# Splitting a projection evenly or not: all of the Bm products in slot 6, a chunk's final sum moved into the next body, and the carry of a scan in its own column

## The diff under test

- `scan`: the scanned tiles get a ninth column per row of the batch, which stands first. ScalarE copies the last value of the scan before into it (`carry`, slot 5, ahead of `square`). The two VectorE instructions that added the carry to the first column are gone, and the scan runs over 576 elements where it ran over 512.
- `from_inp(project, 1)`, six matmuls, moves from slot 7 of TensorE's body to slot 6, next to the other six.
- `finish`, a chunk's final sum on VectorE, moves from slot 7 to slot 2 of the next body, ahead of `residual`; `residual` waits for it, as it overwrites the x1 that `finish` reads.
- The end of body 0: `ternary(1)` moves from between `rest_all` and `rest_low` of the second chunk to slot 1 of body 1; the scan of the third chunk moves from the end of body 0 to slot 0 of body 1, and that body's `norm_stats` and `norm_mean` move to its slot 2; ten idle matmuls stand ahead of `from_rest` in body 0 where six stood.

```diff
-        cx2 = sb("cx2", [P, K, B, T])
-        keep = sb("keep", [P, K, B, T])
-        r = sb("r", [P, K, B, T])
+        cx2 = sb("cx2", [P, K, B, T + 1])
+        keep = sb("keep", [P, K, B, T + 1])
+        r = sb("r", [P, K, B, T + 1])
...
-        TERNARY_AT = {(0, 4): 0, (0, 6): 2, (0, 7): 1, (1, 3): 3, (1, 5): 4, (2, 0): 5, (2, 1): 6, (2, 3): 7}
+        TERNARY_AT = {(0, 4): 0, (0, 6): 2, (1, 1): 1, (1, 3): 3, (1, 5): 4, (2, 0): 5, (2, 1): 6, (2, 3): 7}
...
+            nc.gpsimd.memset(cx2[:, :, :, 0], 0.0)
...
+            def carry(q):
+                act.wait_ge(r_set, upto(q))
+                nc.scalar.copy(cx2[:, :, :, 0], r[:, :, :, T]).then_inc(r_carried, 1)
+
...
-                nc.scalar.activation(cx2[:, :, :, :], cx[:, q[1] % 2, :, :, :], ACT.Square).then_inc(squared, 1)
+                nc.scalar.activation(cx2[:, :, :, 1:T + 1], cx[:, q[1] % 2, :, :, :], ACT.Square).then_inc(squared, 1)
...
                         if norm:
+                            carry(project)
                             square(norm)
...
                 dve.wait_ge(squared, upto(q))
                 if exists(plus(q, -1)):
-                    for k in range(K):
-                        last = nc.vector.scalar_tensor_tensor(
-                            out=cx2[:, k, :, 0], in0=r[:, k, :, T - 1], scalar=cols[:, C_DECAY + k:C_DECAY + k + 1],
-                            in1=cx2[:, k, :, 0], op0=ALU.mult, op1=ALU.add)
-                    last.then_inc(r_first, 1)
-                    dve.wait_ge(r_first, upto(plus(q, -1)))
+                    dve.wait_ge(r_carried, upto(plus(q, -1)))
...
                 dve.wait_ge(bo_added[par], landed(q))
+                if exists(plus(q, -2)):
+                    dve.wait_ge(y_set, upto(plus(q, -2)))
                 dve.wait_ge(att_sum, upto(q))
...
                 rest_all(NEXT_CHUNK)
-                ternary(1)
                 rest_low(NEXT_CHUNK)
-                scan(THIRD)
...
                     if j == 0:
-                        if norm:
+                        if norm and peeled != 1:
                             norm_stats(norm)
                         if attend:
                             state_low(attend)
-                        if norm:
+                        if norm and peeled != 1:
                             norm_mean(norm)
+                        if peeled == 1:
+                            scan(project)
...
                             ret_low(project)
+                        if exists(plus(c, -3)):
+                            finish(plus(c, -3))
                         if attend:
                             residual(attend)
+                        if peeled == 1:
+                            norm_stats(norm)
+                            norm_mean(norm)
...
-                        if ffn:
+                        if ffn and peeled == NC - 1:
                             finish(ffn)
...
-            WARM = {"start": 26, "ret": 20, "top": 8, "bm": 8, "rest": 6}
+            WARM = {"start": 26, "ret": 20, "top": 8, "bm": 8, "rest": 6, "first_rest": 10}
...
                 from_inp(NEXT_CHUNK, 1)
-                keep_warm(WARM_STEP)
+                keep_warm(WARM["first_rest"])
                 from_rest(NEXT_CHUNK)
...
                         if j == 6:
                             from_inp(project, 0)
+                            from_inp(project, 1)
                         if j == 7:
-                            from_inp(project, 1)
                             from_rest(project)
```

More of the change, by code:

```diff
@@ L147, in build @@
         stats1, mean1, vare1, rstd1, xh1_set = (sem(n) for n in ("stats1", "mean1", "vare1", "rstd1", "xh1_set"))
-        squared, r_first, r_set = sem("squared"), sem("r_first"), sem("r_set")
+        squared, r_carried, r_set = sem("squared"), sem("r_carried"), sem("r_set")
         xh1_t = sem("xh1_t")
@@ L473, in _ @@
             scaled_high(a_hi, WA, S_A)
+            carry((0, 0))
             square((0, 1))
@@ L517, in first @@
                 rest_high(NEXT_CHUNK)
+                carry(NEXT_CHUNK)
                 square(THIRD)
@@ L616, in retain @@
                                         ret_ps[:, :].rearrange("p (k t b) -> p k t b", k=K, t=T),
-                                        r[:, :, :, :].rearrange("p k b t -> p k t b"), ALU.mult).then_inc(ret_set, 1)
+                                        r[:, :, :, 1:T + 1].rearrange("p k b t -> p k t b"), ALU.mult).then_inc(ret_set, 1)
             def ret_low(q):
@@ L783, in _ @@
             for k in range(K):
-                last = nc.vector.tensor_scalar(keep[:, k, :, 1:T], keep[:, k, :, 1:T],
+                last = nc.vector.tensor_scalar(keep[:, k, :, 1:T + 1], keep[:, k, :, 1:T + 1],
                                                cols[:, C_DECAY + k:C_DECAY + k + 1], None, ALU.add)
```

## The computation

```python
def step(carry, xs):                      # one position, for all 32 rows of the batch
    r, state = carry
    qt, kt, vt = xs                       # qt: layer-normed x; kt = vt: the context
    r = decay * r + kt * vt
    retained = (qt * r).reshape(B, D)
    inp = retained @ Wi.T + bi
    gate = jax.nn.sigmoid(inp @ Wg.T + bg)
    blended = gate * state + (1.0 - gate) * inp
    state = jnp.tanh(blended @ A.T + inp @ Bm.T)
    out = state @ Wo.T + bo
    return ((r, state), out)
...
x = x + jnp.tanh(g_xattn[0]) * out_of_all_steps
h = jax.nn.relu(jnp.einsum('bsd,fd->bsf', layernorm(x), Wq1) + b1)
out = jnp.einsum('bsf,df->bsd', h, Wq2) + b2
x = x + jnp.tanh(g_ffn[0]) * out
```

## Where the time went without the edit

| | |
|---|---|
| time, median of 3 runs | 333.91 us (333.72 to 334.59) |
| the profiled execution: its own time, its span | 334.08 us, 332.0 us |
| PE busy | 310.6 us (94%) |
| DVE busy | 292.4 us (88%) |
| ACT busy | 223.4 us (67%) |
| PE idle before a step, waiting for `m_hi` (L1015) | 9.1 us, 18 times |
| DVE idle before `inp_lo` (L626), waiting for ACT | 9.9 us, 14 times |
| the scan on DVE (L606), 128x512, from 120 to 260 us | 1224 ns each |

### Profiler output for the unedited kernel

How to read it: one execution, slowest core, us unless ns; L and a number is a source line. 1 busy time by engine, 2 the same in 40 slices (tenths; PEclk the granted TensorE clock), 3 DMA queues, 4 the chain that set the end, 5 groups by cost and what they waited for, 6 DMA issues and landing times. The chain is left out here.

```text
span 332.0 us, 10139 instructions
## 1 busy us (share of the span) xinstructions
PE 310.6 (94%) x3817; PEld 280.8 (85%) x3817; DVE 292.4 (88%) x872; ACT 223.4 (67%) x515; POOL 74.3 (22%) x110
## 2 busy tenths in 40 slices
PE   7889797999999999999999999999999999999995
PEld 5678676898989898998989898989989898998784
DVE  4899788999898999989898989989898989897763
ACT  4675446675759586775758586767757585856694
POOL 2021123122131213131131222131311312141230
PEclk9999989999999999999999999999999999999999
DMA  7903413317152443416160534324171515152321
GB/s 255 405 10 95 96 34 60 70 34 160 34 110 82 67 128 47 114 42 147 32 158 32 95 95 63 126 35 123 35 155 32 95 32 95 35 76 54 65 33 63
DMA packets 19399, 29.16 MB, mean 88 GB/s; under 512 B 1840, under 2 KB 10288, under 8 KB 19120
## 3 DMA queue, kind: packets, MB, share of 16 engines
q0 software_dynamic: 8720, 8.39, 17.7%
q1 hardware_dynamic: 10224, 19.93, 17.6%
q10 hardware_dynamic: 432, 0.53, 0.4%
HBM read 16.26 MB, written 4.19 MB: 62 GB/s over the span
## 5 line engine op out<-in xcount | busy, mean ns | idle before, releaser
L440 ACT ACTIVATE state<-pre_ps,sc 128x64 f32<-128x64 f32 x128 | 40.0, 312 | 79.6 <-PE pre_ps L1021 77.7
L430 ACT ACTIVATE hid<-hid_ps,b_s 128x256 f32<-128x256 f32 x120 | 50.2, 470 | 11.2 <-PE hid_ps L1060 9.8
L1072 PE MATMUL y_ps<-w_q,h_lo 128*128 128x256 bf16 x240 | 55.5, 272 | 0.0
L1060 PE MATMUL hid_ps<-xt_hi,w_q 128*128 128x256 f16 x240 | 55.5, 272 | 0.0
L1060 PE MATMUL hid_ps<-xt_lo,w_q 128*128 128x256 f16 x240 | 55.5, 272 | 0.0
L1072 PE MATMUL y_ps<-w_q,h_hi 128*128 128x256 bf16 x240 | 55.5, 272 | 0.0
L1015 PE MATMUL pre_ps<-m_hi,a_hi 128*128 128x32 f16 x508 | 42.6, 178 | 9.2 <-DVE m_hi L654 9.1
L1015 PEld LDWEIGHTS pre_ps<-m_hi,a_hi 128*128 128x128 f16 x508 | 33.9, 96 | 16.7 <-DVE m_hi L654 13.2
L703 DVE TENSOR_TENSOR h_lo<-hid,h_hi 128x512 f16<-128x512 f32 x60 | 41.1, 686 | 3.1 <-ACT h_hi L436 1.4
L1015 PE MATMUL pre_ps<-m_hi,a_lo 128*128 128x32 f16 x508 | 41.5, 176 | 0.0
L436 ACT CAST h_hi<-hid 128x512 f16<-128x512 f32 x60 | 37.1, 619 | 1.9
(11 more groups left out here) (176 smaller groups left out, 916.9 us busy)
## 6 DMA issues: line engine op xcount, KB each, us to landing
x_norm<-x_in SPq DMA_DIRECT2D x16, 256.0 KB, 2.8
cx<-ctx_in SPq DMA_DIRECT2D x16, 256.0 KB, 3.0
x_res<-x_in SPq DMA_DIRECT2D x16, 256.0 KB, 2.7
x_res<-bo_g POOLq DMA_DIRECT2D x16, 256.0 KB, 4.8
x<-b_g POOLq DMA_DIRECT2D x15, 256.0 KB, 3.9
y_out<-y SPq DMA_DIRECT2D x15, 256.0 KB, 2.0
w_raw<-w_in SPq DMA_DIRECT2D x2, 1024.0 KB, 9.1
wsq<-wsq_in SPq DMA_DIRECT2D x3, 256.0 KB, 5.9
```

Source lines behind the costliest of these rows:

```text
L430: last = nc.scalar.activation(hid[:, p % 2, u, :], hid_ps[p % 2][:, u * N:(u + 1) * N], ACT.Relu, bias=b1_s[:, 2 * p + u:2 * p + u + 1], s ...
L440: nc.scalar.activation(state[:, q[1] % 2, :, step_cols(j)], pre_ps[q[1] % 2][:, :].rearrange("p (k n) -> p k n", k=K)[:, :, step_cols(j)], ...
L1060: last = nc.tensor.matmul(hid_ps[p % 2][:, u * N:(u + 1) * N], w1_q[:, k, cut], v[:, par, k, :], start=n == 0, stop=n == len(terms) - 1)
L1072: last = nc.tensor.matmul(y_ps[:, t * D:(t + 1) * D], h[:, f, t * P:(t + 1) * P], w2_q[:, f, :], start=f == 0 and t == 0 and h is h_hi, st ...
```

## On the chip

Change in run time: -2.6%.

The changed kernel takes 325.53 us (median of 4 runs, 324.80 to 325.96), the kernel before 334.25 us (median of 4 runs, 333.72 to 334.76): a ratio of 0.9737 with a 95% interval from 0.9712 to 0.9762, by which the change takes 8.8 us off. The profiled execution took 325.5 us, and its span is 322.6 us where it was 332.0.

The account below looks back on a forecast made before the run. The prediction took TensorE to bound the middle of the kernel, waiting for `m_hi`. 14 bodies at 0.58 us give 8.1 us, the end of body 0 1.5 us: 333.9 - 9.6 = 324.3 us, range 321.5 to 329.5.

Parts of the forecast that it names:

- The end of body 0: VectorE stood 1.83 us before a 0.75 us ternary piece; of these 2.6 us, 1.5 us counted as won.
- they fill it, and slot 7 gets shorter by as much: TensorE ahead of step 7: six moved matmuls, 0.7 us, fill the 0.65 us hole and shorten slot 7 equally.
- What VectorE loses with the carry: VectorE ahead of `m_hi`: two instructions of 0.46 us go, the scan grows 0.15 us, so `m_hi` comes 0.3 us earlier.
- `m_hi` will not be late: Step 7's new earlier start: `m_hi` comes 0.3 us earlier on VectorE, so TensorE need not wait for it.
- The sum in slot 2: The 0.74 us sum goes ahead of slot 4, where VectorE idles 0.76 us, so the loop takes it in.
- The size a body: Each of 14 bodies wins 0.58 us, a little less than the 0.65 us hole, 8.1 us in all.
- The way to the other side: The sum in slot 2 makes `m_hi` late for steps 3 and 4: 337 us; chance of slower by over 0.3%, 0.04.

Follow-up runs that it names:

- the reorder alone: The kernel before with the six from_inp(project, 1) matmuls in slot 6 and nothing else of the change: 334.55 us against 334.38, ratio 1.0003.
- the first four kernels: Kernel before with only the six matmuls moved, 334.55 us; changed kernel with matmuls moved back, 327.76, sum left in slot 7, 326.43, or no carry column, 331.06.

## Review

### Why the prediction was right in its time and wrong in its reason

**The main cause.** The gain is above all a body's length, 18.34 us before and 17.79 after, 14 times, and two thirds of that come from the carry column: with it alone the kernel took 329.97 us where the old one took 333.94 (ratio 0.9873, 0.9848 to 0.9899), and a body 17.98 us, 0.36 of the 0.55 us. The second source is the end of body 0, alone 2.4 us, a part of which goes with the granted clock. The bodies have three rings through VectorE, TensorE and ScalarE. A ring is a chain of instructions, each released by the one before, that leads from VectorE's `inp_lo` in slot 4 (the low half of the input product) to the `inp_lo` of the next body; the longest one sets the length of a body. All three begin with VectorE's unbroken work from `inp_lo` on, go from there to TensorE and through step 3 of the next body, and come back through ScalarE. The first leaves VectorE at `m_hi` of step 7 and takes 18.33 us before the change. The second leaves it at `m_lo` of step 2 of the next body, 18.34 us. The third leaves it at `rest_lo` in slot 7, 18.12 us in a kernel in which the reorder and the moved sum had cut the other two; in the changed kernel it takes 17.82 us. The two instructions of the carry and the scan lie in all three. The reorder shortens the first alone, the sum's move the second alone, so each of these two pays only when the other ring is cut as well. On top of the carry and the new end of body 0, a body took 17.98 us with the reorder and without the sum's move, 17.99 us with the sum's move and without the reorder, and 17.79 us with both: together they brought 0.19 us a body.

**The step that failed** was "they fill it, and slot 7 gets shorter by as much": I took the hole of 0.65 us on TensorE ahead of step 7 for time that six more matmuls there would win, and TensorE for what bounds the bodies. With the six matmuls moved and nothing else changed, the hole was filled and the kernel took 334.55 us where the old one took 334.38, a ratio of 1.0003 (0.9980 to 1.0026). The second ring, equal in length to 0.02 us, held the body, and the trace of the kernel before showed no wait on it: the products with its `m_lo` started 0.30 us behind it, and 0.28 us is the least that was measured there, in the kernel with the reorder alone. The Trainium skill, in "Perfetto Trace Analysis", section "Identifying the Most-Contended Engine", says to optimize the engine of highest occupancy first, and to judge TensorE there by MFU and the busy share of its weight loads, as the busy time of its matmuls is no good measure of its headroom. By the weight loads VectorE stood first in the kernel before (88%, weight loads 85%), by the busy time of the matmuls, with 94%, TensorE did. The runs agree with the page: work moved on TensorE alone brought 0, work taken off VectorE alone 4.0 us. The same page says in its section "Optimization Strategies" that where the matmul engine is idle, the engines that block it are to be improved; that too led to VectorE here, as TensorE's hole waited for VectorE's `m_hi`.

**What VectorE loses with the carry** was right in size. I said 0.46 us less for the two instructions and 0.15 us more for the longer scan, 0.3 us in sum; `m_hi` of step 7 starts 6.04 to 6.11 us after `inp_lo` where it was 6.41. I held this for a condition of the filled hole, "`m_hi` will not be late"; it was the gain itself. ScalarE's copy for it took 0.31 us a body and delayed nothing that shows: with the carry column alone a body got shorter by 0.36 us, as much as VectorE lost. The 64 elements more cost the scan 0.13 us (1224 to 1355 ns), 2.05 ns each. Two of VectorE's passes without a scan, one over 256 elements (the norm of x1, 409 ns) and one over 512 (`rest`, 683 ns), lie 1.07 ns apart for each further element, an estimate as they are different instructions. The Trainium skill says in "DVE: opcode table, instruction layouts, handler registers and perf-mode slots", section "Datapath and trigger behaviour", that the scan runs at half throughput; these two slopes agree, their ratio is 1.9.

**The sum in slot 2**, ahead of the place where VectorE idled, was right for the bodies and missed at the end. VectorE's 0.76 us ahead of `inp_lo` did take it in: there is no idle time left there. With the sum left in slot 7, and all else changed, a body took 17.98 us, 0.19 us more. But I left out the last full body, which projects no chunk and has a short slot 2: there step 3 came 0.59 us later, and the end of the kernel gave back 0.8 us in all.

**The size a body**, 0.58 us, was 0.55 us as measured. It came near by luck: I took it from the hole less a little, and what the carry took off all three rings (0.36 us) and the other two moves off the first two (0.19 us) happened to be about as much.

**The end of body 0** was right in kind. I counted 1.5 us, and it brought 2.4 us alone; `rest_lo` there starts earlier, by 2.1 us in the changed kernel. But that is a median over executions with a fall of the granted clock in body 1, which won 0.9 to 1.5 us of span, and executions with little or none, which won 2.5 to 2.8 us; my count left the clock out.

**In sum**, by the spans: 14 x 0.55 = 7.7 us, 2.4 us at the end of body 0, and 0.8 us given back, 9.3 us; the spans differ by 9.4 us and the times by the ratio 0.9737, 8.8 us, as the time outside the span was 2.1 us in the one profiled execution and 2.9 us in the other. The clock fell in the profiled execution of the old kernel and not in that of the new one; in two other executions of the new one, at a mean clock of 0.993 and 0.995, the span was 323.5 and 324.2 us instead of 322.6. I had said 9.6 us. That the total came near is luck too: what I counted too little at the end of body 0, 0.9 us, made up for the 0.8 us at the end of the kernel that I left out.

**The way to the other side**, that the sum makes steps 3 and 4 late in each body, came true in the last full body alone, where step 3 waited 0.50 us. Only in the kernel with all of the change but the carry column did it show in the bodies: there `m_lo` of step 3 came late in every second one, which took 18.23 to 18.26 us where the others took 18.12.

### What to carry to other kernels

A wait on the busiest engine is worth its length only if no other ring of the same length runs beside it: before filling a hole, follow the ring from one body to the same point of the next (here `inp_lo` to `inp_lo`), once for every place at which it can leave an engine that looks less busy, and add up each. Work that lies in all rings is worth its full length, even where the engine that does it shows idle time in every body. When work is moved to a slot because that slot has room in the loop, look at the first and last bodies too, where the slot may be short.

### What the runs showed of the hardware that was not expected

The granted clock of TensorE fell from 1.00 to between 0.5 and 0.6 (2.4 to about 1.2 GHz) for some 4 us in body 1, in five of the eight profiled kernels, and not at a fixed place: at 40 to 44, 48 to 52 or 52 to 56 us. In the kernel before it fell at 40 to 44 us, after two stretches of 2 us in which PE was busy for 0.89 and 1.08 us; with the new end of body 0 alone that hole was gone and the clock fell at 48 to 52 us instead; in the profiled execution of the whole change it did not fall at all, though PE was busy for only 0.72 us of 46 to 48 us. The four executions of the changed kernel had spans of 322.6 and 322.8 us at a mean clock of 1.000, and 323.5 and 324.2 us at 0.993 and 0.995, so such a fall goes with about 1 us there. In the kernel before it shows less: of the 13 executions run beside the first four kernels one had a mean clock of 1.000 and a span of 331.6 us, the others 0.992 to 0.995 and 331.7 to 333.5 us. What decides whether it comes was not settled.
